# Where TensorE picks a body by width: once a unit and once a group, or once a slot and once a pass, with a slot's last results turned back in the next slot's body

## The chip, the cores and the metric

The kernel runs on one core of a Trainium2 chip. Its time is the device time of one execution in microseconds; less is better. A core has TensorE (PE: matmuls, and weight loads shown as PEld), VectorE (DVE), ScalarE (ACT), GpSimd (POOL) and SyncE (SP, which here only issues transfers). Each has its own sequencer, which runs its program: it tests branches, adds to registers, waits on semaphores, and hands the work to its engine. Rows of a sequencer alone have a q: PEldq is TensorE's.

## The reference

```python
# x: 4 x 1024 x 1024; per batch: cross attention, then a mixture of 8 experts, top 2
kv = ctx @ W_k.T + b_k
sim = layernorm_over_j((layernorm(x) @ kv) @ kv.T * 1024 ** -0.5) * ln_gamma + ln_beta
x = x + softmax(sim)
h = layernorm(x)                       # 4096 rows
probs = softmax(h @ gate_w)            # 8 experts
topk_w, topk_idx = top_k(probs, 2);  topk_w /= topk_w.sum(-1)
# each row goes through both of its experts:
y = (silu(h @ w1[e]) * (h @ w3[e])) @ w2[e]          # 1024 -> 3584 -> 1024
x = x + sum_of_both(topk_w * y)
```

How many rows an expert gets depends on the data.

## The kernel before, in words

A first part (attention and routing, up to some 560 us) writes for each expert the list of its rows, and cuts the lists into slots: a slot is one expert with up to 1088 rows of its list, in two halves of up to 544 columns. `meta` holds for each of 15 slots the expert and the width (in eighths of the columns of a half, 0 for a slot that isn't used). This run has eight used slots, with 496, 496, 544, 512, 528, 512, 528 and 528 columns.

Every matmul is made in three of reduced precision (high by high, high by low, low by high), and the large products are made by a scheme with seven products for each 2 x 2 blocks. A used slot has two phases:

- units (L1824): 28 times `unit(s, u, n)` (L1681), two for each of 14 pairs of 128 columns of w1 and w3. A unit is seven products; each waits for its weights and for the evictions that free its bank (L1688 to L1715). Up to 512 columns a product is 12 weight loads and 12 matmuls; above, each matmul is made in two parts, so it is 24 and 24. The first unit's product 6 waits for an eviction that DVE makes behind its first sum of staged w2 tiles; POOL loads those tiles (`stage_pair`, L1948) after the scatters of the slot before.
- the down phase (L1833 to L1858): `turn_rows` (L1780) transposes a block of rows for the next slot, then seven passes (p) over 14 tiles in five groups of `down(s, p, i3, n)` (L1717). After a pass, TensorE turns results: passes 1, 4, 5 and 6 end in `turn_back` (L1802), which transposes the results of that pass into PSUM so that ACT and DVE can scale the rows and POOL can scatter them by indirect DMA; passes 0, 2 and 3 end in `turn_rows`, pass 2 with `turn_tail` (L1792) too.

A matmul's number of columns is fixed in its instruction, so `unit` and `down` exist once for each of eight widths (`WIDTHS`, L65: 256, 384, 448, 480, 496, 512, 528, 544), and `by_width` (L1765) picks one by three nested compares. An `If` goes straight on where its condition holds and jumps where it doesn't. So the bodies stand in the program in the order in which the compares are written: 544, 528, 512, 496, 480, 448, 384, 256. The pick is made inside the loop over units (28 times a slot) and inside the loop over groups (35 times a slot).

The other engines follow the same slots with three bodies of their own (up to 512 columns, 528, 544). The order on each engine is written out by hand; semaphores order the engines among each other. `s_acc[d]` counts the evictions of bank pair d, 15 in a slot; the first unit of a slot waits for all of the slot before (L1701), the last of which are the scaled rows of pass 6.

## Time and profile before

| | us |
|---|---|
| time, median of 3 runs | 7869.36 (7847.52 to 7878.46) |
| the profiled execution | 7854.22 |
| its span | 7852.5 |
| PE busy | 7385.4 (94%) |
| PEld busy | 6600.8 (84%) |
| DVE busy | 5046.7 (64%) |
| ACT busy | 2873.4 (37%) |
| POOL busy | 906.6 (12%) |

The granted TensorE clock was 0.97 of full speed on average. Slots begin at about 604, 1474, 2324, 3267, 4158, 5094, 5970 and 6904 us (their first unit's first matmul). In a timeline row, [3.12 <-issue] means that the engine had been idle for 3.12 us before, and that nothing which the profile shows ended that; with a name in place of issue, that operation did. In a row of one source line, the numbers behind xN are the shortest, median and longest duration in ns, then the start of the first and of the last.

### The profile page before, as it was taken

The page shows a single profiled execution, that of the slowest core. Times are in us where ns is not written, and L with a number is a line of the kernel's source. Part 1 is how long each engine was busy: PE and PEld are TensorE (multiplying, and loading weights), DVE is VectorE, ACT ScalarE, POOL GpSimd, SP SyncE. Part 2 cuts the span into 40 slices and gives each one's busy share as a digit, 9 for nine tenths or more (in the row PEclk, how much of TensorE's full clock was granted, in tenths as well). Part 3 has the DMA queues.
Part 4 walks back from the last instruction along what each step waited for, and adds up shares of the span by engine and source line. Part 5 has one row for each costly group of instructions (what it writes and reads, how often), then busy time and mean ns, then how long its engine had stood idle before and what let it go on. Part 6 is the DMA issues. An engine that isn't in the chain of part 4 may idle for free.

```text
span 7852.5 us, 139132 instructions
## 1 busy us (share of the span) xinstructions
PE 7385.4 (94%) x45405; PEld 6600.8 (84%) x45406; DVE 5046.7 (64%) x8017; ACT 2873.4 (37%) x4875; POOL 906.6 (12%) x1344
## 2 busy tenths in 40 slices
PE   8959999899999999899999999999999999999998
PEld 5547877788779999888778999878778999999998
DVE  6767766577556665577556665577655665566655
ACT  2323334333443334333343333433343333433343
POOL 2330010100110010100010001100111001110011
PEclk8979999999999999999999999999999999999999
DMA  3333446544664445544564445544564445644455
GB/s 118 107 106 132 166 163 193 164 160 164 192 186 140 147 154 180 155 156 156 175 189 140 155 142 184 174 147 157 175 188 155 149 149 167 187 142 148 150 181 162
DMA packets 683970, 1247.95 MB, mean 159 GB/s; under 512 B 50528, under 2 KB 286448, under 8 KB 683632
## 3 DMA queue, kind: packets, MB, share of 16 engines
q1 hardware_dynamic: 584240, 935.24, 36.3%
q0 software_dynamic: 99392, 309.05, 12.2%
q8 instruction: 109, 1.79, 0.1%
q14 instruction: 229, 1.88, 0.1%
HBM read 840.81 MB, written 405.38 MB: 159 GB/s over the span
## 4 chain that ended last, share of the span: by engine, by line
PE 85%; issue 3%; DVE 2%; DMA 2%; ACT 0%; POOL 0%; SPq 0%; DVEq 0%; POOLq 0%; ACTq 0%
PE pair L1693 56%; PE pair L1726 27%; PE pair L1808 1%; DVE wl L1333 1%; DMA raw<-hd 1%; DMA raw<-in_L_ffn_w 1%; DVE sil L1336 0%; DVE hid L1336 0%; PE pair L1789 0%; DVE sil L1554 0%; ACT wh L1106 0%; DVE sil L1333 0%; POOL out_x L1926 0%; DVE xl L1333 0%; DVE hid L1424 0%
## 5 line engine op out<-in xcount | busy, mean ns | idle before, releaser
L1693 PE MATMUL pair<-xh,wh 128*128 128x264 f32 (+3 forms) x9408 | 2520.7, 322 | 100.5 <-issue 76.6
L1693 PE MATMUL pair<-xh,wl 128*128 128x264 f32 (+3 forms) x9408 | 2521.4, 323 | 12.9 <-issue 12.9
L1693 PE MATMUL pair<-xl,wh 128*128 128x264 f32 (+3 forms) x9408 | 2516.4, 322 | 0.0
L1333 DVE TENSOR_TENSOR wl<-raw,wh 128x512 fp32r<-128x512 f32 (+2 forms) x1875 | 1260.9, 692 | 1030.6 <-ACT wh L1106 1028.3
L1693 PEld LDWEIGHTS pair<-xh,wh 128*128 128x128 f32 x9408 | 1582.2, 190 | 240.7 <-issue 115.3
L1693 PEld LDWEIGHTS pair<-xh,wl 128*128 128x128 f32 x9408 | 1576.9, 189 | 141.7 <-issue 13.9
L1693 PEld LDWEIGHTS pair<-xl,wh 128*128 128x128 f32 x9408 | 1577.2, 189 | 122.4
L1106 ACT ACTIVATE wh<-raw 128x512 fp32r<-128x512 f32 (+2 forms) x1875 | 1136.9, 628 | 1351.3 <-PE pair L1693 611.8
L1726 PE MATMUL pair<-wh 128*128 128x264 f32 (+3 forms) x4704 | 1141.6, 326 | 144.4 <-issue 77.4
L1726 PE MATMUL pair<-wh,wl 128*128 128x264 f32 (+3 forms) x4704 | 1264.8, 323 | 0.0
L1726 PE MATMUL pair<-wl,wh 128*128 128x264 f32 (+3 forms) x4704 | 1264.5, 323 | 0.0
L1106 ACT ACTIVATE wh<-sums 128x512 fp32r<-128x512 f32 x900 | 566.3, 631 | 1545.2 <-PE pair L1693 1517.3
L1726 PEld LDWEIGHTS pair<-wh 128*128 128x128 f32 x4704 | 762.4, 191 | 231.7 <-issue 115.6
L1889 POOL TENSOR_TENSOR ticks<-ticks 128x1 f32<-128x1 f32 x316 | 115.9, 367 | 6333.5 <-DVE xg L1333 3276.3
L1726 PEld LDWEIGHTS pair<-wl,wh 128*128 128x128 f32 x4704 | 794.3, 191 | 62.8
L1726 PEld LDWEIGHTS pair<-wh,wl 128*128 128x128 f32 x4704 | 793.4, 191 | 63.1
L1333 DVE TENSOR_TENSOR wl<-sums,wh 128x512 fp32r<-128x512 f32 x900 | 616.8, 687 | 203.1 <-ACT wh L1106 195.0
L1336 DVE TENSOR_TENSOR part<-part,pair 128x512 f32<-128x512 f32 (+2 forms) x448 | 312.7, 698 | 469.6 <-PE pair L1693 469.6
L1333 DVE TENSOR_TENSOR wl<-part,wh 128x512 fp32r<-128x512 f32 (+1 forms) x272 | 186.5, 691 | 353.5 <-ACT wh L1106 353.1
L1106 ACT ACTIVATE wh<-part 128x512 fp32r<-128x512 f32 (+1 forms) x272 | 170.7, 630 | 421.1 <-PE pair L1726 397.8
L1109 ACT ACTIVATE sil<-sil 128x512 f32<-128x512 f32 (+2 forms) x336 | 215.5, 641 | 273.5 <-DVE sil L1336 262.3
L1336 DVE TENSOR_TENSOR sil<-part,pair 128x512 f32<-128x512 f32 (+2 forms) x368 | 254.8, 693 | 36.4 <-PE pair L1693 33.0
(253 smaller groups left out, 5473.4 us busy)
## 6 DMA issues: line engine op xcount, KB each, us to landing
raw<-in_L_ffn_w SPq DMA_DIRECT2D x226, 1024.0 KB, 7.8
raw<-hd SPq DMA_DIRECT2D x720, 272.0 KB, 3.6
hd<-hid SPq DMA_DIRECT2D x112, 1088.0 KB, 4.4
hd<-sil SPq DMA_DIRECT2D x112, 816.0 KB, 6.8
raw<-w2s SPq DMA_DIRECT2D x256, 256.0 KB, 3.3
w2v<-in_L_ffn_w POOLq DMA_DIRECT2D x112, 512.0 KB, 3.6
xg<-in_L_ffn_w POOLq DMA_DIRECT2D x112, 512.0 KB, 4.7
w2s<-w2v POOLq DMA_DIRECT2D x112, 512.0 KB, 5.2
```

Of the source, the lines that this page charges most:

```text
L1106: return nc.scalar.activation(out, in_, ACT.Copy)
L1109: return nc.scalar.activation(out, in_, ACT.Silu)
L1333: return V.tensor_tensor(out, a, b, ALU.subtract)
L1336: return V.tensor_tensor(out, a, b, ALU.add)
L1693: mm = pe.matmul(to[:, c, 0:hi - lo], entry(w, e)[:, ks], x[:, e, k, lo:hi], start=begin and k == 0 and i == 0, stop=k == KH - 1 and i == ...
L1726: mm = pe.matmul(pair[d][:, ch, 0:hi - lo], down_w(w, b)[:, d * P:(d + 1) * P], down_h(h, b)[:, lo:hi], start=begin, stop=end, skip_group_ ...
L1808: mm = pe.transpose(o, yT[:, d, j * P:j * P + r], ident[:, :])
L1889: G.tensor_tensor(ticks[:, 0:1], ticks[:, 0:1], ticks[:, 1:2], ALU.add).then_inc(s_tick, 1)
```

## The change

The pick is made once for the units of a slot, and once for each pass; the loops over units and over groups stand inside the picked body. Work around the loops goes into the same bodies: `turn_rows` ahead of pass 0 is now in `down_pass`, under `If(p == 0)`, and the `turn_back` that ended pass 6 is now at the start of the next slot's `units`, under `If(s > 0)`. For it the width of the slot before is read again from `meta` (`width_of_last`). The loop over slots has one round more, and the first slot that isn't used turns back the results of the last used one. The compares ask for less instead of more, so that the bodies stand in ascending order of width. The calls of `turn_rows` after passes 0, 2 and 3 become one.

```diff
-                    with pe.If(width > WIDTHS[half] // 8):
+                    with pe.If(width < WIDTHS[half] // 8 + 1):
+                        between(lo, half)
+                    with pe.Else():
                         between(half + 1, hi)
-                    with pe.Else():
-                        between(lo, half)
...
-            def turn_back(s, p, k, width):
+            def turn_back(s, p, width):
...
-            def slot(s, width):
-
+            def width_of_last(s):
+
+                return pe.value_load(meta[0:1].rearrange("a r m -> a (r m)")[:, bass.ds(2 * META - 1 + s, 1)], min_val=0,
+                                     max_val=N8_MOST)
+
+            def last_rows(s):
+
+                turn_back(s - 1, EP - 1, width_of_last(s))
+
+            def units(s, n):
+
+                with pe.If(s > 0):
+                    last_rows(s)
+                    pe.nop()
                 with pe.Fori(0, UNITS2) as u:
-                    by_width(width, lambda n: unit(s, u, n))
+                    unit(s, u, n)
+
+            def down_pass(s, p, n):
 
                 def read(q):
                     if q == 0:
...
-                turn_rows(xg, 1, read, s_xg, s * 128 + 32)
+                with pe.If(p == 0):
+                    turn_rows(xg, 1, read, s_xg, s * 128 + 32)
+                    pe.nop()
+                with pe.Fori(0, GROUPS) as i3:
+                    down(s, p, i3, n)
+
+            def slot(s, width):
+
+                by_width(width, lambda n: units(s, n))
                 with pe.Fori(0, EP) as p:
-                    with pe.Fori(0, GROUPS) as i3:
-                        by_width(width, lambda n: down(s, p, i3, n))
+                    by_width(width, lambda n: down_pass(s, p, n))
 
                     def evicted(q):
                         pe.wait_ge(s_acc[q], s * EVENTS + 3 + 2 * p)
 
                     with pe.If(p > 3):
-                        turn_back(s, p, p - 3, width)
+                        with pe.If(p < EP - 1):
+                            turn_back(s, p, width)
+                            pe.nop()
+                        pe.nop()
                     with pe.Else():
                         with pe.If(p == 1):
-                            turn_back(s, p, 0, width)
+                            turn_back(s, p, width)
                         with pe.Else():
-                            with pe.If(p == 0):
-                                turn_rows(xg, 1, evicted, s_xg, s * 128 + 64)
-                            with pe.Else():
-                                turn_rows(xg, 1, evicted, s_xg, s * 128 + p * 32 + 32)
-                                with pe.If(p == 2):
-                                    turn_tail(s_acc[1], s * EVENTS + 4 + 2 * 2, s_xgt, s * 16 + 16)
-                                    pe.wait_ge(s_tq, s + 2)
-                                    pe.nop()
+                            with pe.If(p > 0):
+                                pe.wait_ge(s_xg, s * 128 + p * 32 + 32)
+                                pe.nop()
+                            turn_rows(xg, 1, evicted, s_xg, s * 128 + 64)
+                            with pe.If(p == 2):
+                                turn_tail(s_acc[1], s * EVENTS + 4 + 2 * 2, s_xgt, s * 16 + 16)
+                                pe.wait_ge(s_tq, s + 2)
                                 pe.nop()
                             pe.nop()
                         pe.nop()
...
-            with pe.Fori(0, SLOTS) as s:
+            with pe.Fori(0, SLOTS + 1) as s:
                 width = slot_value(pe, 2, s, N8_MOST)
                 with pe.If(width > 0):
                     slot(s, width)
+                with pe.Else():
+                    with pe.If(width_of_last(s) > 0):
+                        last_rows(s)
+                        pe.nop()
+                    pe.nop()
                 pe.nop()
```

## Rows read from the trace of the kernel before

**Rows 1.** The page, part 1: busy us, share of the span, instructions.

```profile
PE 7385.4 (94%) x45405; PEld 6600.8 (84%) x45406; DVE 5046.7 (64%) x8017; ACT 2873.4 (37%) x4875; POOL 906.6 (12%) x1344
```

**Rows 2.** Waits of PE: us in total, times, longest us.

```profile
PE pair L1693 <- issue: 89.5, 17, 15.0
PE pair L1726 <- issue: 77.4, 25, 11.6
```

**Rows 3.** Line L1772, the compares of the pick, 630 to 1130 us.

```profile
L1772 PEldq COMPARE_BRANCH  x78: 77/202/208, 644.7 to 1115.5; - x78
```

**Rows 4.** Busy us by stretch: length, PE, PEld, DVE, ACT, POOL, clock, DMA, GB/s.

```profile
1497.30:2007.80 510.50, 508.80 (x2268) 426.40 (x2268) 374.83 (x587) 178.28 (x290) 44.72 (x93) 1.00 0.47 162
```

**Rows 5.** The page, part 3: packets, MB, share of 16 engines.

```profile
q8 instruction: 109, 1.79, 0.1%
```

**Rows 6.** Line L1876, the branch back to the slot loop's top, 5083 to 5093 us.

```profile
L1876 PEldq COMPARE_BRANCH  x1: 3722/3722/3722, 5083.5 to 5083.5; - x1
```

**Rows 7.** Line L1772, the first pick of slots 2, 7, 5 and 1.

```profile
L1772 PEldq COMPARE_BRANCH  x3: 65/65/65, 2322.9 to 2323.1; - x3
...
L1772 PEldq COMPARE_BRANCH  x3: 65/65/1754, 6901.6 to 6901.8; - x3
...
L1772 PEldq COMPARE_BRANCH  x3: 65/77/4177, 5088.4 to 5092.7; - x3
...
L1772 PEldq COMPARE_BRANCH  x3: 65/4581/6213, 1461.7 to 1466.4; - x3
```

**Rows 8.** The first unit's closing branch, slots 2, 3, 7; PE's timeline behind slot 2's.

```profile
L1772 PEldq COMPARE_BRANCH  x4: 65/66/3721, 2345.0 to 2349.5; - x4
...
L1772 PEldq COMPARE_BRANCH  x4: 70/152/3717, 3292.7 to 3297.4; - x4
...
L1774 PEldq COMPARE_BRANCH  x1: 3305/3305/3305, 6929.8 to 6929.8; - x1
...
2350.47 0.51 PE L1693 MATMUL pair<-xh,wh 128*128 128x272 f32 x2 [3.12 <-issue]
```

**Rows 9.** Start of the down phase, slot 0 (closing branch, picks) and slot 7.

```profile
L1774 PEldq COMPARE_BRANCH  x2: 3714/4882/6049, 1145.7 to 1168.1; - x2
...
L1772 PEldq COMPARE_BRANCH  x6: 68/238/8073, 1138.2 to 1160.8; - x6
...
L1774 PEldq COMPARE_BRANCH  x1: 8624/8624/8624, 7499.4 to 7499.4; - x1
```

**Rows 10.** The same stretch in slot 2 (picks, chain) and slot 0 (timeline).

```profile
L1772 PEldq COMPARE_BRANCH  x7: 65/68/179, 2922.6 to 2929.4; - x7
...
2925.81 11.48 DMA raw<-hd
...
2939.16 6.02 PE pair L1726 x25
...
1161.65 0.75 PE L1726 MATMUL pair<-wh 128*128 128x496 f32 x1 [11.64 <-issue]
```

**Rows 11.** PE's timeline: turn_back of pass 6 in three slots.

```profile
2317.12 1.97 PE L1808 MATMUL pair<-ident,sil 128*128 128x128 f32 x16 [1.22 <-DVE sil L1336]
...
3257.05 2.35 PE L1808 MATMUL pair<-ident,sil 128*32 128x128 f32 x20 [1.06 <-DVE sil L1336]
...
6895.51 2.35 PE L1808 MATMUL pair<-ident,sil 128*32 128x128 f32 x20 [1.06 <-DVE sil L1336]
```

**Rows 12.** DVE's timeline at slot 5's start; the chain at slot 2's.

```profile
5103.78 0.69 DVE L1333 TENSOR_TENSOR sums<-raw 128x512 f32<-128x512 f32 x1 [15.59 <-issue]
...
2338.51 4.11 DMA xg<-in_L_ffn_w
```

**Rows 13.** Slot 1's later passes: closing branches; PE's timeline behind turn_rows.

```profile
L1774 PEldq COMPARE_BRANCH  x33: 169/169/174, 2029.3 to 2304.6; - x33
...
2060.85 1.16 PE L1726 MATMUL pair<-wh 128*128 128x496 f32 x4 [1.36 <-issue]
```

**Rows 14.** The end of the chain.

```profile
7838.81 0.19 POOL ticks L2001
```

## The prediction

> **What bounds the kernel.** I read the busy shares first: TensorE is busy 94% of the span, no other engine over 64% [rows 1]. So only what lets TensorE stand still, or what comes in front of work that is never covered, can move the time. Then its waits: the two largest are on nothing that the profile shows, 89.5 us ahead of L1693 in 17 stops and 77.4 us ahead of L1726 in 25 [rows 2]. Those 167 us are the change's field. Is it the picking by width? No: between 630 and 1130 us the pick runs 26 times, three compares each, 0.08 us where a compare goes straight on and 0.2 where it jumps [rows 3], and in the same kind of stretch of the next slot TensorE is busy 508.8 of 510.5 us [rows 4]. The sequencer runs about 2 us ahead of the matmuls, and the 1 us of a pick disappears in that. What stops TensorE are single branches that take 3 to 8 us, always where code is entered that has not run for a while. TensorE's instructions are fetched then: the profile counts 109 transfers on one instruction queue, 1.79 MB, 16 KB each [rows 5].
>
> They stand at four places in each of the eight slots:
> (a) the loop's top, L1876: 3.3 to 4.0 us, e.g. 3.72 [rows 6];
> (b) the first pick into unit(): nothing where the body follows directly (544 columns, 0.065 us), 1.75 us where it is the next one (528), 4.18 us at 512, 4.58 and 6.21 us at 496, one far jump after another [rows 7];
> (c) the way out of the first unit's body, over all other bodies, to the end of the loop: 3.72 us in slots 2 and 3, 3.31 in slot 7, eight of them in all [rows 8];
> (d) the pick into down() and the way out of its first group: 6.05, 8.07 and 3.71 us in slot 0, 8.62 in slot 7 [rows 9].
>
> **Part by part.** The sum is made on the profiled execution (7854.2 us, span 7852.5), which is 15 us under the median of 7869.4.
>
> Loop over units inside the body. (c) goes: the jump back now stays in 182 instructions (7 products of 12 weight loads and 12 matmuls, and 14 waits and branches). A stall of 3.72 us leaves a gap of 3.12 us [rows 8]; eight times, at some 3.2 from start to start: **-26 us**. That is safe. The 1 us of a pick in each other unit is worth 0, by rows 4.
>
> Loop over groups inside the body. In (d), the way out of the first group goes too, but most of it covers another wait: in slot 2 no branch stalls there (0.18 us at most), and the matmuls of the third tile still start at 2939.2, 16.6 us after the pick began (2922.6), behind a load of 11.48 us [rows 10]; a stall of 8.62 us in slot 7 lies in that load's shade. Slot 0 alone of those with rows here loses more (it resumes at 1161.65, with a gap of 11.64 [rows 10], 23.5 us after its pick began at 1138.1 [rows 9]); slot 3 repeats its pattern. Down to 16.6 us, **-14 us** for both. The far jump to the turns comes at the end of pass 0 instead, where nothing hides it: for the four slots up to 512 columns one stall like (c), **+13 us**. For the wide ones the turns are the next piece of code: 0.
>
> Entry of the down phase. Now two or three far jumps stand there (out of unit's body, into the pick, to the leaf) ahead of turn_rows, where a wide slot had none. At 3.7, 4.2 and 3.1 us less the 2 us lead this is 9 us; turn_rows (1.7 us), the waits and the first tiles' matmuls then end about 18 us after the point where the pick began before, against the 16.6 us of the load: +1.5 us for four wide slots, **+6 us**; bounds 0 (all in the load's shade) and +5 each.
>
> The bodies' sizes. Each width's copy of units() gets a turn_back (some 60 instructions), each copy of down_pass() a turn_rows (some 40). A slot's code grows from about 3010 to 3860 instructions, and the order of the widths is turned: 256 stands first, 528 and 544 last. The eight slots here have 496, 496, 544, 512, 528, 512, 528, 528 columns, so every one now jumps over the four narrow bodies (some 990 instructions), and the wide ones once or twice more.
>
> The slot's last results. This is the term that decides. Before, turn_back of pass 6 waits 1.1 us for the eviction and then runs [rows 11], and (a) and (b) come behind it. After, it stands behind (a) and (b), and behind two reads of a width (1.1 us each, between the end of L1876's branch at 5087.2 and the first compare at 5088.4 [rows 6, 7]). Does the next slot's start care? Yes: DVE scales the turned rows, then comes to its own new code (idle 15.6 us in slot 5, next operation 5103.8 [rows 12]); POOL scatters them, and only then loads the stage tiles (4.11 us, from 2338.51) that DVE adds ahead of the eviction that product 6 waits for [rows 12]. From the start of turn_back to the end of the first unit (its closing branch) it is 27.9 us in slot 2 (2317.12 to 2345.0), 35.6 in slot 3 (3257.05 to 3292.7), and 34.3 in slot 7 (6895.51 to 6929.8), where TensorE's own stalls are the longer chain [rows 8, 11]. I take 27.9 us as the least that the POOL chain allows at 528 and 544, and 35.6 for 512. The new start of turn_back, after the last matmul of pass 6: lead -1.6, top 3.8, width 0.9 to 1.1, first far jump 4.0 = 7.1; at 512 one near jump +3.3; at 528 one far jump +4.5; at 544 that and two more near ones +11; width and waits +1.4. That is 8.5, 11.8, 13 and 20 us against 1.3 to 1.6 before.
> - slot 1 (496): 7 us later, and the second far jump (6.2) goes: 0
> - slots 3, 5 (512): 10 us each, chain bound: +20
> - slots 4, 6, 7 (528): 11.7 later, 6.3 of slack: +5.4 each, +16
> - slot 2 (544): +18
> Together **+54 us**. Bounds: -10 (the fetched pieces happen to lie together, so that (a) and (b) cost as before, and only slot 1 gains) and +80 (each jump at the 6.2 us of rows 7).
>
> Passes. The pick before a later pass is not hidden after turn_rows: the gap is 1.36 us, all control [rows 13]. Wide leaves now lie on the jumping side of each compare (0.2 for 0.07 us), and p == 0 is tested too: 0.3 us, three times a slot: **+7 us**. Behind a turn_back the gap is a wait for an eviction: 0.
>
> The end. After the last turn_back come the scaling and the scatters, the last of POOL's work at 7838.81 and the span's end behind it [rows 14]; it is put behind (a) and two reads: **+5 us**.
>
> Sum: -26 - 14 + 13 + 6 + 54 + 7 + 5 = **+45 us**: 7899 for such an execution, 7914 for the median.
>
> The Trainium skill (Runtime: NRT & Kernel Launch, Instruction fetch mechanics) says that TensorE's instruction memory holds 2048 instructions in blocks of 256, and that a branch to what is not held waits for a fetch. Rows 5 agree with the block's size and rows 7 with the wait; by it a pass loop of 1470 instructions in 7 blocks, with the block fetched ahead, would fill the memory to the last block, and anything less would give the third rival below.
>
> **Rivals.**
> 1. Faster (0.12). The far jumps of a slot's start fall into time that was lost anyway, turn_back is as early as now, and what remains is the removal: -26, -14, slot 1's second jump -7, +7: 7829. For it: the 8.62 us in slot 7 that cost nothing. Against: at the slot's start nothing is queued; the jump into a leaf now comes ahead of the turn, not behind it. It decides if turn_back starts under 5 us after pass 6.
> 2. No change (0.18). Gains and losses as above, but the start's chain has more slack than slot 2 shows: half of the 54 is hidden, 7869 to 7890.
> 3. The pass loop doesn't fit (0.10). In the old one nothing stalls from the second pass on (33 ways out of a body, 0.174 us at most [rows 13]), with some 1170 instructions from its top to its end; the new one has 1470. If it evicts its own code, each later pass pays what slot 0 paid once, 6.0 + 8.1 + 3.7 less the lead of 2 us each: 12 us in 48 passes, +580: 8490.
> The forecast has 0.60.
>
> **Numbers.** 7914 us. The forecast's own range is 7880 to 7960; with no change and some of the faster case below, and the start's upper bound above, 7840 to 8000. A measurement of this kernel tells about 0.5% (39 us) from no change: slower 0.55 (three quarters of the forecast and rival 3), same 0.35, faster 0.10.
>
> **What would show it.** Right: no 3 us branch at the end of the first unit; L1876 and the picks of a slot's start with two or three stalls of 3 to 6 us, and turn_back 8 to 20 us after pass 6, most in the 544 slot; a stall at the end of pass 0 in slots 0, 1, 3, 5; more than 109 instruction transfers. Wrong: turn_back within 5 us; product 6 of the first unit waiting for nobody although turn_back is late; stalls in passes 2 to 6.

## The result, and the profile after

The change makes the kernel slower. Its median is 7925.5 us over four runs (7916.7 to 7935.1) against 7868.6 us for the kernel before (four runs, 7847.5 to 7878.5): ratio 1.0083, interval 1.0065 to 1.0101. The profiled execution of the changed kernel took 7935.1 us (span 7933.4), that of the kernel before 7854.2 (span 7852.5), so the two traces differ by 81 us and the medians by 57. Compare the traces with that in mind: the changed kernel's profiled execution is the longest of its four.

First the busy times of the page, as in [rows 1], and the instruction queue, as in [rows 5]:

```profile
PE 7396.3 (93%) x45405; PEld 6612.0 (83%) x45406; DVE 5046.0 (64%) x8017; ACT 2878.3 (36%) x4875; POOL 903.2 (11%) x1344
...
q8 instruction: 125, 2.05, 0.1%
```

The same 45405 matmuls take 11 us more; the other 70 us are idle time of TensorE. Instruction transfers rise from 109 to 125. Where does the engine stand? These are its largest waits, with the total, how often, and the longest, as in [rows 2]:

```profile
PE pair L1789 <- issue: 101.8, 19, 12.9
PE pair L1808 <- issue: 97.3, 9, 15.7
PE pair L1726 <- issue: 49.9, 24, 3.6
PE pair L1693 <- ACT part L1106: 21.3, 3, 9.8
```

The 89.5 us of issue ahead of the products of a unit (L1693, [rows 2]) have left the list, and those ahead of the down products (L1726) fell from 77.4 to 49.9. In their place stand 97.3 us ahead of L1808, the matmuls of turn_back, and 101.8 us ahead of L1789, those of turn_rows. The standing was moved from behind the turns to in front of them, and it grew: branches of over 1 us on TensorE's sequencer are 50 with 212 us in all, where there were 41 with 183 us.

The start of slot 2 (544 columns) shows the pattern. Branches at the far compares first, then TensorE's timeline behind them (start, length, group, and in brackets the idle time ahead of it):

```profile
L1899 PEldq COMPARE_BRANCH  x1: 3333/3333/3333, 2305.0 to 2305.0; - x1
...
L1772 PEldq COMPARE_BRANCH  x3: 3062/4094/4994, 2309.3 to 2318.5; - x3
```

```profile
2323.19 0.69 PE L1808 MATMUL pair<-ident,sil 128*128 128x128 f32 x2 [15.71 <-issue]
2324.77 3.20 PE L1808 MATMUL pair<-ident,sil 128*128 128x128 f32 x14 [0.89 <-issue]
...
2353.24 0.82 PE L1693 MATMUL pair<-xh,wh 128*128 128x272 f32 x2 [5.81 <-DVE sil L1336]
```

One branch to the loop's top and three compares of 3.1 to 5.0 us: 15.5 us in all, and turn_back begins 16.1 us after pass 6's last matmul begins, where that was 1.3 to 1.6 us before. The last row is the price: the first unit now waits 5.81 us for DVE ahead of a product. So it is in each slot: in the kernel before only slot 3's first unit waits over 0.5 us for another engine (1.75 us for ACT, 2.59 for DVE), in the changed kernel those of slots 1 to 7 all do, the longest wait of each being 2.5 us (slot 4) to 9.8 us (slot 3). The chain of waits goes through the load of the stage tiles, as in [rows 12]:

```profile
2338.63 4.34 issue
...
2346.69 5.07 DMA xg<-in_L_ffn_w
...
2353.24 1.95 PE pair L1693 x7
```

Here is what I had not foreseen. Windows around a turn_back, with the columns of [rows 4] (the seventh is the granted clock); first two slots after the change, then two before it:

```profile
2323.00:2329.00 6.00, 3.89 (x16) 3.14 (x16) 1.50 (x2) 1.68 (x3) 0.05 (x1) 0.60 0.00 0
...
5126.00:5132.00 6.00, 4.08 (x21) 3.67 (x21) 2.24 (x3) 1.90 (x4) 0.19 (x1) 0.66 0.00 0
```

```profile
2317.00:2319.00 2.00, 1.88 (x16) 1.73 (x16) 2.00 (x4) 0.69 (x1) 0.00 (x0) 1.00 0.04 8
...
5082.00:5086.00 4.00, 2.35 (x20) 2.09 (x20) 4.00 (x7) 1.63 (x3) 0.00 (x0) 1.00 0.02 4
```

After 13 to 16 us of standing still the granted clock of the stretch is 0.60 to 0.66, a mix with the lower of the two levels (1.2 GHz), where it was 1.00 (2.4 GHz). The turn itself then takes longer:

```profile
5126.77 3.98 PE L1808 MATMUL pair<-ident,sil 128*32 128x128 f32 x20 [13.00 <-issue]
```

It took 2.35 us in [rows 11] for the same 20 matmuls. So a late turn_back is also a slow one, by 1.6 to 2.1 us (slot 2's by 2.8, with the stop of 0.89 us shown above), and what waits for it waits for both.

The other place is the entry of the down phase. Behind the units (slot 1, then slot 2) turn_rows starts after 6.4 and 12.7 us of standing, and slot 2's picks there are three branches of 3.3 to 7.2 us, where [rows 10] had none over 0.18:

```profile
2001.64 1.97 PE L1789 MATMUL pair<-ident,xg 128*128 128x128 f32 x8 [6.39 <-issue]
...
2939.82 1.96 PE L1789 MATMUL pair<-ident,xg 128*128 128x128 f32 x8 [12.70 <-issue]
...
L1772 PEldq COMPARE_BRANCH  x3: 3295/3584/7187, 2925.2 to 2932.2; - x3
```

I then cut both traces into the same stretches, at the starts of matmuls (the last one of pass 6, the second unit's first, the last unit's last), and took the difference per slot (us, after minus before):

| stretch | slot 0 | 1 | 2 | 3 | 4 | 5 | 6 | 7 | sum | forecast |
|---|---|---|---|---|---|---|---|---|---|---|
| columns | 496 | 496 | 544 | 512 | 528 | 512 | 528 | 528 | | |
| end of pass 6 to second unit | +2.2 | -0.3 | +16.7 | +9.4 | +5.6 | +13.0 | +5.3 | +9.9 | +62 | +28 |
| units 2 to 28 | | | | | | | | | -7 | 0 |
| last unit to end of pass 6 | -11.0 | +2.4 | +10.2 | -1.1 | +4.3 | +6.6 | +3.3 | +5.9 | +20 | +12 |
| last pass 6 to end of span | | | | | | | | | +6 | +5 |

The sum is +81 us, against +45 in the forecast. The forecast's +28 is its 54 less the 26 of the closing branches; its +12 is -14, +13, +6 and +7.

### The profile page after: what moved, and what is told of

Same layout as the page of the kernel before. It is cut to its first block, busy times and chain, and to the rows that moved or that the text cites. A ratio compares the mean times of both kernels' runs of the same rounds, so it can differ in the third digit from the quotient of the medians.

```text
span 7933.4 us, 137402 instructions
## 1 busy us (share of the span) xinstructions
PE 7396.3 (93%) x45405; PEld 6612.0 (83%) x45406; DVE 5046.0 (64%) x8017; ACT 2878.3 (36%) x4875; POOL 903.2 (11%) x1344
## 4 chain that ended last, share of the span: by engine, by line
PE 84%; issue 5%; DVE 2%; DMA 1%; POOL 0%; ACT 0%; POOLq 0%; DVEq 0%; ACTq 0%; SPq 0%
PE pair L1693 55%; PE pair L1726 27%; PE pair L1808 1%; PE pair L1789 1%; DVE wl L1333 1%; DMA raw<-hd 0%; POOL out_x L1954 0%; DVE sil L1336 0%; DVE hid L1336 0%; DMA xg<-in_L_ffn_w 0%; DVE sil L1554 0%; ACT wh L1106 0%; DVE sil L1333 0%; DVE xl L1333 0%; DMA part<-x_rows,id_g 0%
## 5 line engine op out<-in xcount | busy, mean ns | idle before, releaser
L1693 PE MATMUL pair<-xh,wh 128*128 128x264 f32 (+3 forms) x9408 | 2515.1, 321 | 71.2 <-ACT part L1106 21.3
L1693 PE MATMUL pair<-xh,wl 128*128 128x264 f32 (+3 forms) x9408 | 2523.2, 323 | 0.0
L1693 PE MATMUL pair<-xl,wh 128*128 128x264 f32 (+3 forms) x9408 | 2513.7, 322 | 0.0
L1693 PEld LDWEIGHTS pair<-xh,wh 128*128 128x128 f32 x9408 | 1583.1, 190 | 212.0 <-issue 89.5
L1693 PEld LDWEIGHTS pair<-xh,wl 128*128 128x128 f32 x9408 | 1575.9, 189 | 127.7
L1693 PEld LDWEIGHTS pair<-xl,wh 128*128 128x128 f32 x9408 | 1571.7, 189 | 122.5
L1726 PE MATMUL pair<-wl,wh 128*128 128x264 f32 (+3 forms) x4704 | 1257.2, 321 | 0.0
L1726 PE MATMUL pair<-wh,wl 128*128 128x264 f32 (+3 forms) x4704 | 1256.7, 321 | 0.0
L1726 PE MATMUL pair<-wh 128*128 128x264 f32 (+3 forms) x4704 | 1137.5, 325 | 78.4 <-issue 49.9
L1726 PEld LDWEIGHTS pair<-wh 128*128 128x128 f32 x4704 | 761.0, 191 | 161.9 <-issue 70.4
L1726 PEld LDWEIGHTS pair<-wl,wh 128*128 128x128 f32 x4704 | 788.5, 190 | 61.2
L1726 PEld LDWEIGHTS pair<-wh,wl 128*128 128x128 f32 x4704 | 788.0, 190 | 61.6
L1336 DVE TENSOR_TENSOR sil<-part,pair 128x512 f32<-128x512 f32 (+2 forms) x368 | 254.7, 693 | 42.2 <-PE pair L1693 39.0
```

The lines of the kernel that those rows point to most:

```text
L1336: return V.tensor_tensor(out, a, b, ALU.add)
L1693: mm = pe.matmul(to[:, c, 0:hi - lo], entry(w, e)[:, ks], x[:, e, k, lo:hi], start=begin and k == 0 and i == 0, stop=k == KH - 1 and i == ...
L1726: mm = pe.matmul(pair[d][:, ch, 0:hi - lo], down_w(w, b)[:, d * P:(d + 1) * P], down_h(h, b)[:, lo:hi], start=begin, stop=end, skip_group_ ...
```

## Experiments

Twelve kernels ran, in three sets; each set has its own runs of the kernel before beside it (medians 7849.8, 7848.9 and 7850.4), and ratios are to those. At such a reference the changed kernel stands at 7914 to 7916 by its ratio; it didn't run beside them. "Start", "units" and "down" are the first three stretches of the table above, always as sums of differences to the kernel before. They come from one traced execution of each kernel, which lies up to 26 us from that kernel's median, so they don't add up to the differences of the medians; they tell where time moved.

### Each part alone

**units_in**: the kernel before, with only the loop over units put inside the body.

```
-                with pe.Fori(0, UNITS2) as u:
-                    by_width(width, lambda n: unit(s, u, n))
+                def units(n):
+                    with pe.Fori(0, UNITS2) as u:
+                        unit(s, u, n)
+                by_width(width, units)
```

> The kernel before, with only the loop over units inside the picked body. Theory: the 3 us stall at the end of each first unit goes (8 times 3.2 = 26 us), and a far jump comes at the end of the units instead, which now fetches what the first unit's end had fetched; 2 us of it lie beside the wait for the last eviction, so some 1.5 to 2 us a slot come back: 12 to 16 us faster in sum, ratio 0.998. Rival (the 1 us of control a unit was on the path after all): 27 more times 8 times some tenths, over 40 us faster.

7813.3 us (7804.9 to 7822.0), ratio 0.9956 [0.9943, 0.9969]: 36 us faster, where I expected 12 to 16 and the rival over 40. Start -20.9, units -21.5, down -6.4. The start is what eight closing branches should give (-26 forecast). The unit stretches gave 21 us where my theory had none. They look like half of the rival's price, but aren't the picks: where they come from stands under "The units' stretches" below. There are 103 instruction transfers; the down phase's waits stay:

```profile
PE pair L1726 <- issue: 88.3, 30, 8.5
PE pair L1693 <- issue: 71.2, 10, 15.7
```

**groups_in**: the kernel before, with only the loop over groups inside (the same edit around down()).

> The kernel before, with only the loop over groups inside the picked body. Theory: in slots 0 and 3, where three stalls follow each other in the first two groups, 14 us go; in the other slots the load of the third tile hides them; at the end of pass 0 the four narrow slots pay a far jump of 3.3 us (13 us): within 10 us of the time before. Rival (stalls in the first group are all on the path): 8 in each slot, 60 us faster.

7869.3 us, ratio 1.0019 [1.0005, 1.0032]. Slots 0 and 3 gained 6.7 and 6.8 us, in sum the 14 expected; but units_in, which leaves the down phase alone, has 8.0 and 9.7 us less there too, so that isn't shown to be this edit's. The down phase as a whole lost 14.9 us: slot 5 alone +14.3, with stalls of 3.5 to 3.9 us at its entry and at the ends of passes 0 to 4, and one of 8.45 us at the entry of pass 1. That loop gave 123 transfers. The two loops are thus not one good idea: one pays, the other doesn't.

**tb_home**: the changed kernel with the last turn_back back at the end of its own slot.

```
 def units(s, n):
-    with pe.If(s > 0):
-        last_rows(s)
...
     with pe.If(p > 3):
-        with pe.If(p < EP - 1):
-            turn_back(s, p, width)
...
+        turn_back(s, p, width)
...
-            with pe.Fori(0, SLOTS + 1) as s:
+            with pe.Fori(0, SLOTS) as s:
```

> The changed kernel, with one part undone: the turn_back of pass 6 stands at the end of its own slot again; both loops stay inside the picked bodies, the ascending order too. Theory (the slot's start is longer because turn_back waits behind the fetches of the next slot's code, and the chain over DVE and POOL starts with it): turn_back starts 1.3 to 1.6 us after pass 6 again, the 60 us that the changed kernel loses between pass 6 and the second unit shrink to some 10 (the picks of the wide bodies still jump far, but behind turn_back), and the time is 45 to 60 us under the changed kernel's: about 7870, ratio to before 1.000 (0.997 to 1.003). Rival (the length and order of the code alone cost the time, wherever turn_back stands): 7910 or more.

7889.1 us (7887.9 to 7894.6), ratio 1.0052 [1.0039, 1.0065]. The start's loss is gone (-0.7 for +62), so it hangs on the moved turn. And it hangs on the turn alone, not on a late first unit: over slots 1 to 7 the first unit begins 127 us in sum after pass 6 here, 129 us in the changed kernel and 81 us in the kernel before, and from there to the second unit it is 157 us here and 211 in the changed kernel. With the turn on time, a first unit that begins as late waits over 0.5 us for no other engine. This is slot 2's, 22.7 us after pass 6 (22.0 in the changed kernel):

```profile
2328.60 0.81 PE L1693 MATMUL pair<-xh,wh 128*128 128x272 f32 x2 [19.07 <-issue]
```

But the kernel is only 26 us faster than the changed one, because the down phase lost 42.2 us, with added stalls of 2.7 to 3.3 us at L1862 behind pass 0 in seven slots, and in slots 0 and 1 two more behind pass 1 (3.7 to 3.8 us at the pick's end, 2.0 to 2.1 at L1813 in turn_back). Its largest waits:

```profile
PE pair L1789 <- issue: 116.1, 17, 13.7
PE pair L1693 <- issue: 103.5, 10, 19.1
```

I expected about 7870 and was wrong by 19 us: other jumps had become far, in passes that I hadn't touched. I take it that moving the code did it; no run here separates that from its amount.

### Is it the move, or what stands ahead of it?

**tb_first**: the changed kernel with one copy of the turn, ahead of the pick by width in place of one in each width's body.

```
 def units(s, n):
-    with pe.If(s > 0):
-        last_rows(s)
-        pe.nop()
...
 def slot(s, width):
+    with pe.If(s > 0):
+        last_rows(s)
+        pe.nop()
     by_width(width, lambda n: units(s, n))
```

> The changed kernel with turn_back of the slot before once, ahead of the pick, in place of once in each width's units body: still in the next slot, behind the branch to the loop's top. Theory (the picks' far jumps ahead of turn_back are the loss): turn_back starts 4 to 6 us after pass 6, the picks come behind it, beside the chain over DVE and POOL; pass 6 to the second unit takes 35 to 45 us in place of 42 to 52, and the time is 35 to 55 us under the changed kernel's. Rival (it is enough that turn_back is in the next slot at all, or that the code is cold): under 15 us.

7841.5 us (7834.9 to 7851.5), ratio 0.9987 [0.9977, 0.9997]: 73 us better than the changed kernel, where I expected 35 to 55 (the down phase gave 19 us that I hadn't counted on). Start +1.0, units -11.7, down +1.6. The turn now starts 3.6 to 5.7 us after pass 6, behind the loop's top alone:

```profile
5085.89 4.01 PE L1808 MATMUL pair<-ident,sil 128*32 128x128 f32 x20 [5.42 <-issue]
```

The turn is in the next slot still, and nearly all of the start's 62 us is back, although the far jumps of the pick are there as before, now behind the turn (3.8, 4.9 and 6.8 us in slot 2). What costs is the far jumps of the pick ahead of it, not the move across the loop's top.

**order_back**: the changed kernel with the compare of the kernel before, so that 544 follows directly again.

```
-                    with pe.If(width < WIDTHS[half] // 8 + 1):
-                        between(lo, half)
+                    with pe.If(width > WIDTHS[half] // 8):
+                        between(half + 1, hi)
                     with pe.Else():
-                        between(half + 1, hi)
+                        between(lo, half)
```

> The changed kernel with the compares as before (width greater than), so that the bodies stand from 544 down to 256. Theory (far jumps set the start of turn_back): at a slot's start 544 jumps nowhere and 528 to the next body, so turn_back starts some 5 us after pass 6 in the 544 slot, 7 to 8 in the 528 slots (16 and 13 to 15 in the changed kernel), but 496 and 512 jump as far; the way out of the wide unit bodies and down bodies becomes far in turn, 2 to 4 us a slot. Sum 10 to 30 us under the changed kernel. Rival (only the amount of code counts, not its order): the same time within 8 us.

7853.1 us (7845.7 to 7859.4), ratio 1.0005 [0.9995, 1.0016], 61 us better than the changed kernel where I expected 10 to 30. Start +9.0, down -9.1, 108 transfers. In the 544 slot the turn starts 4.3 us after pass 6 in place of 16.1, in the others 6.2 to 11.1:

```profile
2306.36 2.69 PE L1808 MATMUL pair<-ident,sil 128*128 128x128 f32 x16 [3.93 <-issue]
```

Two lines of no meaning to the computation are worth most of the change's loss, since the widths of this input lie at the upper end.

### How large is the field?

**four_before**, **four_after**, **four_units_in**: the kernel before, the changed one and units_in, with the four bodies that no slot here uses left out. A slot narrower than 496 would run at 496.

```
-WIDTHS = (256, 384, 448, 480, 496, 512, 528, 544)
+WIDTHS = (496, 512, 528, 544)
```

> The kernel before with four widths (496, 512, 528, 544) in place of eight: the slots here use none of the others, so the same work is done, and TensorE's loop over slots is some 1880 instructions instead of 3010. Theory (the long branches are fetches of code that was pushed out): after slot 0 nearly none is left, instruction transfers on that queue fall from 109 to under 40; the gain is 23 (first units) plus 10 (slot 1's start) plus 15 (second stall of the 528 slots) plus 7 (slot 3's down phase), less what the chain over DVE and POOL keeps: 40 to 60 us faster, ratio 0.993 to 0.995. Rival (a long branch has another cause, as the semaphores or the queue behind it): the same number of long branches and no change.

> The changed kernel with four widths (496, 512, 528, 544) in place of eight, same work here. Theory: the loss of the changed kernel is fetched code, not the order of its work; with some 2300 instructions in the loop over slots and 900 in the loop over passes few blocks are pushed out, turn_back starts 4 to 8 us after pass 6 in place of 13 to 16, and the time is within 20 us of the kernel before with the same four widths (7752): 7735 to 7775. Rival (turn_back behind the pick costs by itself, through the chain over DVE and POOL): 30 us or more above that kernel.

> The kernel before with only the loop over units inside the picked body, and four widths. If the two gains are the same one (the far jump out of the first unit's body is a fetch, and with four widths nothing has to be fetched), they don't add up: 7745 to 7760, as with four widths alone (7752). Rival (the loop inside also saves control on the path): 7725 or less.

four_before: 7752.2 us (7751.8 to 7757.3), ratio 0.9878 [0.9863, 0.9892], 98 us faster where I expected 40 to 60. Start -39.7, units -10.4, down -50.8. Branches of over 1 us fall from 41 (183 us) to 12 (46 us):

```profile
q8 instruction: 35, 0.57, 0.0%
...
PE pair L1726 <- issue: 32.2, 14, 4.7
...
PE pair L1693 <- issue: 19.4, 5, 4.9
```

four_units_in: 7753.6 us, ratio 0.9873 [0.9854, 0.9891]. The same: with near jumps there is nothing left for the loop inside to remove, and the two gains are one.

four_after: 7834.0 us (7817.6 to 7843.9), ratio 0.9973 [0.9962, 0.9984]. It is 82 us over four_before, so the change costs no less with four bodies than with eight; in my expectation that was the rival's case. Its turn still starts 7.3 to 9.4 us after pass 6 ahead of slots 2 to 7 (start +21.0 for -39.7). Slots 0 and 1 have, besides, one stall in each pass. The row has 19 branches of L1772 in slot 1, the median 77 ns, the longest 4172; below it is the same slot in the kernel after, where the 3.73 us stand at the end of pass 0 and none of the 23 compares behind it takes over 0.22 us:

```profile
L1772 PEldq COMPARE_BRANCH  x19: 65/77/4172, 2034.8 to 2294.5; - x19
```

```profile
L1772 PEldq COMPARE_BRANCH  x24: 70/120/3730, 2039.9 to 2266.8; - x24
```

```profile
PE pair L1808 <- issue: 57.2, 8, 9.1
...
PE pair L1726 <- issue: 43.5, 25, 3.3
...
PE pair L1789 <- issue: 26.9, 18, 3.7
```

Fewer bodies do not of themselves mean fewer stalls (107 transfers against 35): they fell to 35 in the one kernel and stayed at 107 in the other. I take it that what counts is which pieces of code are entered between two uses of the same one; no run here shows that by itself.

### Does the start pay for every microsecond?

**still_ahead** and **still_behind**: the kernel before, with a loop of 24 rounds in which TensorE's sequencer does nothing, ahead of pass 6's turn_back or behind it.

```
+            def stand_still(p):
+                with pe.If(p == EP - 1):
+                    with pe.Fori(0, 24) as i:
+                        pe.wait_ge(s_ident, 2)
+                    pe.nop()
...
                     with pe.If(p > 3):
+                        stand_still(p)          # still_behind: below the next line
                         turn_back(s, p, p - 3, width)
```

> The kernel before, with TensorE's sequencer held still for some 11 us (a loop of 24 rounds around a wait that is long met) in pass 6 alone, ahead of turn_back. It measures the price of a late turn_back by itself, with no code moved. Theory (the chain over DVE and POOL starts with turn_back): pass 6 to the second unit grows by the whole shift in slots 2, 3 and 5, by the shift less some 6 us in slots 4, 6, 7, and the time by 55 to 85 us. Rival (TensorE's own fetches at the slot's start cover it, nobody waits for turn_back): under 20 us.

> The kernel before, with the same 11 us of standing still in pass 6, behind turn_back, ahead of the next slot. Theory: the chain over DVE and POOL has started already and covers it where it is the longer one: nothing or little in slots 2, 3 and 5, most of it in slots 1, 4, 6 and 7; 25 to 50 us in sum, clearly less than with the same time ahead of turn_back. Rival (only TensorE's own time counts at a slot's start): the same price as ahead of it.

still_ahead: 7887.1 us (7872.4 to 7906.4), ratio 1.0048 [1.0029, 1.0067], +37 us where I expected 55 to 85: the loop stands 8.8 us, but the sequencer's lead takes some of it. turn_back starts 4.6 to 6.7 us later, 39 us over the seven starts. And here too it is slower, by 1.5 to 1.9 us each from first to last matmul, 11.6 in all:

```profile
3265.58 4.20 PE L1808 MATMUL pair<-ident,sil 128*32 128x128 f32 x20 [7.64 <-issue]
```

So the turns end 50 us later, and the seven stretches grew by 37.4: 74% is paid. By slot, 1 to 7, the end of the turn moved by 6.3, 6.3, 8.4, 6.2, 8.4, 6.2 and 8.6 us, and the stretch by 5.2, 5.1, 6.4, 3.2, 9.9, 1.9 and 5.7.

still_behind: 7913.4 us (7900.1 to 7924.2), ratio 1.0083 [1.0060, 1.0105], +63 us. I expected it to cost less than the other, and as a plain comparison that is wrong. But the shifts aren't equal: here the turn is as early and as fast as before, and the time from it to the first unit grew by 9 to 12.5 us, 77 in all, since the loop takes nothing from the lead, and the branch to the loop's top behind it takes 5.6 to 6.5 us in place of 3.2 to 4.0. Of those 77 the seven stretches paid 58.0, 75%.

```profile
3282.36 0.79 PE L1693 MATMUL pair<-xh,wh 128*128 128x512 f32 x1 [19.91 <-issue]
```

The two shares (74% and 75%) look alike but have different bases. Counted at the first unit's first matmul, still_ahead came 38.6 us later in sum and paid 37.4, nearly all; still_behind came 77.4 later and paid 58.0. So a stand behind the turn is covered to a quarter and not, as I expected, for the most part, and whether a microsecond ahead of the turn costs more than one behind it isn't settled by this pair. tb_home and the changed kernel, whose first units begin equally late, settle what the turn adds by being late and slow: 54 us over seven slots.

One by-product: slots 0 and 3 gained 11.2 and 9.8 us in the down phase here, and slot 5 lost 10.5, although nothing of it was edited. At its entry slot 5 now has branches of 3.5, 6.2, 9.1 and 3.8 us, of which the last two were slot 0's before. The code moved by a few instructions, and the expensive entry moved to another slot.

### How near was the pass loop to its limit?

**dead_256** and **dead_512**: units_in, with 256 or 512 instructions in the pass loop that never run (128 or 256 transposes, each a weight load and a matmul, under a condition that is never true).

```
                     with pe.If(p > 3):
                         turn_back(s, p, p - 3, width)
+                        with pe.If(width < 1):
+                            for i in range(128):       # dead_512: 256
+                                pe.transpose(pair[0][:, 0, 0:P], ident[:, :], ident[:, :])
...
```

> The kernel with only the loop over units inside the picked body, and 256 instructions that never run put between turn_back and turn_rows, in the loop over passes. It asks how much more code apart the pass loop bears. Theory (the loop of the changed kernel, which enters seven blocks and has one fetched ahead, just fits): one block more than before still fits, no branch over 1 us in passes 2 to 6, time within 15 us of the same kernel without them. Rival (there is no room over what the kernel before uses): several stalls of 3 to 5 us in each pass, 200 us or more.

> As the kernel with 256 instructions that never run in the loop over passes, with 512 of them. Theory (the memory holds as many blocks as the changed kernel's pass loop needs, no more): one block too many is touched in a pass, the loop evicts its own code, each later pass pays several stalls of 3 to 5 us: 100 to 500 us slower than without them. Rival (code that never runs costs nothing wherever it stands): within 15 us.

dead_256: 7824.2 us (7812.5 to 7838.3), ratio 0.9960 [0.9945, 0.9976], no different from units_in. dead_512: 8204.9 us (8162.2 to 8240.4), ratio 1.0457 [1.0405, 1.0509], some 380 us more. First the branches over the pass loop's dead code and the queue of dead_256 in one slot, then of dead_512:

```profile
L1844 PEldq COMPARE_BRANCH  x10: 68/169/328, 3862.2 to 4128.4; - x10
...
q8 instruction: 112, 1.84, 0.1%
```

```profile
L1844 PEldq COMPARE_BRANCH  x10: 68/3296/4759, 3911.5 to 4247.0; - x10
...
q8 instruction: 303, 4.96, 0.3%
...
PE pair L1726 <- issue: 239.4, 53, 17.8
```

The same branch has a median of 0.17 us in the one and 3.3 us in the other, where each of the slot's seven passes now has a stall there or at L1846, two lines below. In these two kernels a pass loop of some 1170 + 256 instructions stays in the memory; one of 1170 + 512 doesn't. The changed kernel's has 1470.

The page of the Trainium skill that the prediction weighed (Runtime: NRT & Kernel Launch, Instruction fetch mechanics) gives 2048 instructions in blocks of 256 and one block fetched ahead. Some 1690 instructions touch seven or eight such blocks, with the one ahead eight or nine, and some 1430 one fewer; the limit between the two runs agrees with it, if blocks that are only jumped over count as held.

Whether they do wasn't tried: the dead code never runs, so a count of blocks really entered, and the span of addresses from the loop's top to its end, are both still possible as what must fit. Nor is length all of it: four_after's pass loop is shorter than any of these and has a stall in each pass of slots 0 and 1, and groups_in has one in most passes of slot 5.

## Why the prediction was right, and where its sizes were off

The forecast said slower by 45 us; the medians say 57, and the profiled executions 81. Its time of 7914 lies 11 us below the measured 7925. The mechanism was right: the pick's far jumps came ahead of turn_back and turn_rows, and the turns are what others wait for. Step by step:

**Loop over units, -26.** Right in kind: no stall stands at the end of a first unit any more, and units_in alone gained 36 us by the medians, and its trace has 21 us less in the starts. Too small in size: the forecast priced the stall and not the slower clock behind it, worth 12 us more (see the units' stretches below).

**turn_back's start.** Forecast, for the turn ahead of a slot of 496, 512, 528 and 544 columns: 8.5, 11.8, 13 and 20 us after pass 6. The trace has 8.7 (slot 1), 12.9 and 13.3 (slots 3 and 5), 13.0, 13.6 and 14.8 (slots 4, 6 and 7), and 16.1 (slot 2). Good to 1.8 us but for slot 2, where the third and the second compare were not near jumps on top of a far one, but four of 3.1 to 5.0 us in a row with no lead left to lose.

**What the lateness costs, +54.** This is the mis-sized term. The shift itself was right: 80 us over the seven starts forecast, 82 measured. But the seven stretches, each less the 3.2 us of its removed branch, grew by 82 us and not by 54. Of the 28 us between:
- 13 us are the turn itself. Behind such a stand it runs in part at the lower clock level, 3.3 to 4.4 us from its first to its last matmul for 1.7 to 2.1 (slot 2's 4.4 with a stop of 0.9 in it). The forecast left it at its old length.
- 9 us are in slots 4, 6 and 7: 7 of slack that isn't there, 2 of turns that start later than forecast. The turn's end moved by 13.0, 13.6 and 15.4 us there and they paid 8.8, 8.5 and 13.1, so the slack was 4.2, 5.1 and 2.3 us. The forecast took 6.3 for each, from the difference between two slots of different width.
- 5 us are slot 5's alone, which paid 16.2 for a turn that ended 13.6 us later; slots 1, 2 and 3 come out within 1.3 us of the forecast once the slower turn is counted. Slot 5 overpaid in still_ahead too (9.9 for 8.4). Why, I didn't trace.

Slot 0, which has no turn ahead of it, lost 2.2 us where the removal should have given it 3.2: 5 us more. They aren't the change's: the drain ahead of the experts (L136) begins on TensorE's sequencer at 517.5 us in this trace and at 512.5 in that of the kernel before, ahead of any changed code, and in the other kernels' traces at 507.5 to 515.0. So 5 of the 81 us belong to this one execution.

**The down phase, +12.** It measured +20. The stall at the end of pass 0 came as forecast (3.73 us, slot 1):

```profile
L1772 PEldq COMPARE_BRANCH  x1: 3730/3730/3730, 2039.9 to 2039.9; - x1
```

Slot 0 gained more (-11.0), slot 3 lost part of it (-1.1) against the 2.9 us of gain forecast for each, but still_ahead moved these two by -11.2 and -9.8 and units_in by -8.0 and -9.7, both without the edit, so they bear out nothing. The failed step is the wide slots' entry: three branches of 3.3, 3.6 and 7.2 us where the forecast had 3.7, 4.2 and 3.1. The turn stood 12.7 us in slot 2 in place of 9, and the wide slots (2, 4, 6 and 7) lost 10.2, 4.3, 3.3 and 5.9 us for the 2.4 forecast: +14 over it. From the last unit to the first product of pass 0 it is now 15.2 to 16.5 us in these and slots 3 and 5, where it was 3.6 to 7.4.

**The end, +5.** It measured +6. The last turn begins at 7902.18 us, behind one far branch to the loop's top of 3.57 us, and the last tick comes at 7919.71 us, 13.7 us ahead of the span's end as before [rows 14]:

```profile
L1899 PEldq COMPARE_BRANCH  x1: 3571/3571/3571, 7895.1 to 7895.1; - x1
...
7919.71 0.19 POOL ticks L2029
```

**The rivals.** The first needed turn_back within 5 us: it is 8.7 us at best, and of the kernels with the turn in the next slot only tb_first is near that in all slots, with 3.6 to 5.7 and the ratio 0.9987. Its -40 us would not have come even there. The second needed slack in the start's chain for half of the 54; still_ahead shows a quarter of a shift hidden, and here 82 of 95 us (82 of shift, 13 of the slower turn) were paid. The third was told apart by stalls in the passes behind the first, which the changed kernel doesn't have. Its mechanism is real and lay one step away: 256 instructions more are free, 512 cost 380 us. The forecast had +580 for the case that the whole loop is fetched in each pass, so its order is right too. That a shorter loop is safe from it isn't so, as four_after and groups_in show.

**The units' stretches, 0.** The changed kernel gained 7 us there and units_in 21.5. The picks were hidden [rows 3, 4]; the time has two other sources. The first is the clock behind the closing branch's stall: in slots 1, 2 and 4 to 7 of the kernel before, the second unit is 1.6 to 2.6 us longer than those behind it, 12 us in sum, and its first microseconds have a granted clock of 0.50 to 0.66. In slots 0 and 3 it isn't longer. With the columns of [rows 4], slot 2 and slot 3:

```profile
2350.40:2355.00 4.60, 4.53 (x23) 4.53 (x24) 0.00 (x0) 0.00 (x0) 0.87 (x2) 0.63 1.04 371
3298.20:3303.00 4.80, 4.67 (x20) 3.85 (x21) 0.52 (x2) 1.12 (x2) 1.21 (x3) 1.00 0.97 335
```

In the changed kernel and units_in the second unit is as short as the others. These 12 us belong to the removed stall, and the forecast's -26 lacks them. The second source is no effect of an edit: a unit of a 528 slot takes either 20.53 or 20.72 us, the same through the whole slot, 4.8 us for a slot. Which of the two it is changes from kernel to kernel and slot to slot (the short one in slot 7 alone in the kernel before, in all three such slots in units_in, in none in the changed kernel and in dead_256, whose units are those of units_in). So 10 of units_in's 21.5 us in the trace are of this kind, and the changed kernel lost 5 of its 12. Why a unit has two lengths stays open.

**What stays open.** tb_home lost 42 us in a down phase whose code is nearly that of the changed kernel, which lost 20. I take that to be the layout of the code, since four_after's slots 0 and 1 and still_ahead's slots 0 and 5 moved in kind, but I didn't work out the blocks' bounds in any of these kernels. And slot 5 paid 2.6 us more than its turn was late.

**What to use.** With all eight widths it is units_in, at 0.9956 (dead_256, the same kernel with code that never runs, has 0.9960); it beats both kernels. If the widths below 496 may be left out, four_before is at 0.9878, and neither the loop over units inside nor the whole change adds to it.

## What to carry to other kernels

A sequencer's lead of some 2 us hid the 1 us of a pick in each unit here, but no jump to code that isn't held: one of those took 3 to 5 us, more behind another, and a stand at a slot's start was paid to three quarters. So put the work that other engines wait for ahead of such a jump. And count the slower clock behind a stall too: without the closing branches' stalls units_in had 21 us less in the starts and 12 less in the units behind them. Moving work behind a jump saves nothing by itself: tb_first and the changed kernel do the same work in the same slot and differ by 73 us. Try the order of the bodies and their number before rearranging loops: these two edits of a line or two were worth 61 us (to the changed kernel) and 98 us (to the kernel before).

## What the runs showed of the hardware

- A stand of 13 to 16 us shows in the granted clock of the stretch behind it (0.60 to 0.66 for 1.00), and the 20 matmuls of a turn take 3.98 us for 2.35. In still_ahead a stand of 7.6 us was followed by 4.20 us, in tb_first one of 5.4 us by 4.01. The length of the last stop doesn't decide alone: 3.3 us ahead of tb_first's turn before slot 4 left the clock at 1.00, 2.6 us ahead of the second unit of slot 5 in the kernel before was followed by 0.60.
- In the changed kernel the first far branch of an entry took 3.3 to 4.0 us and those behind it 3.1 to 7.2. Closing branches at the down phase's entry of the kernel before took 6.0 to 8.6 us, and the longest of all runs took 9.7 (still_behind).
- TensorE's code can be held across passes: a loop of some 1470 instructions (the changed kernel) had no stall from the second pass on, one of some 1690 (dead_512) had them in every pass, and the same branch went from 0.17 to 3.3 us. A shorter loop is no guarantee: four_after's had a stall in each pass of slots 0 and 1.
- The same unit of 528 columns takes 20.53 or 20.72 us (0.9%) through a whole slot at a granted clock of 1.00, in different slots of different kernels.
- Instruction transfers are a good first number: 33 to 35 in the kernels with 12 long branches, 101 to 127 with 38 to 58, 303 with 156. They don't give the time alone: order_back and dead_256 have 108 and 112, and groups_in with 123 is faster than tb_home with 127 and than the changed kernel with 125, by where the stalls fall.
